# Transposing layer 1's h by SBUF-to-SBUF DMAs and 32 by 32 turns, with the last normalisation on ScalarE

### What is the reference?

```python
def _layer_norm(z, a, b, eps=0.001):
    mu = jnp.mean(z, axis=-1, keepdims=True)
    sigma = jnp.std(z, axis=-1, keepdims=True, ddof=1)
    return (z - mu) / (sigma + eps) * a + b
# x: (64, 128, 384) f32; adj: (64, 128, 128) of 0/1; two layers of W_left, W_right, W_lin (384 x 384)
adj_tri = jnp.triu(adj, k=1)
diag_mask = jnp.triu(adj, k=0) - adj_tri
h = x
for l in range(2):
    m_left = jnp.einsum('bsh,oh->bso', h, W_left[l])
    m_right = jnp.einsum('bsh,oh->bso', h, W_right[l])
    u_left = jnp.einsum('bih,bjh->bij', h, m_left) / sqrt(384)
    u_right = jnp.einsum('bih,bjh->bij', h, m_right) / sqrt(384)
    u = u_left * adj_tri + u_left * diag_mask + u_right * jnp.swapaxes(adj_tri, 1, 2)
    delta_exp_u = jnp.exp(u) * adj
    attention = delta_exp_u / (jnp.sum(delta_exp_u, axis=2, keepdims=True) + 1e-10)
    h_lin = jnp.einsum('bsh,oh->bso', h, W_lin[l]) + b_lin[l]
    h = jax.nn.relu(_layer_norm(jnp.matmul(attention, h_lin), ln_a[l], ln_b[l]))
return _layernorm(x + h, eps=1e-5)
```

### What does the change do?

In 14 of the 16 groups, 16 DMAs copy the normalised `c_sb` into `h_full` in blocks of 32 rows by 96 columns, and VectorE turns 32 by 32 squares in place. ScalarE then applies Relu in place and makes all three high parts, VectorE the three low parts. The first and the last group keep TensorE's transposes. The features of h now lie interleaved by 3 on the partitions, as those of x do, so layer 1's weights and layer 0's scales are loaded and split in that order too. The last normalisation, y_out from c_sb, moves from VectorE to ScalarE, with a shift that VectorE computes in one small instruction; GpSimd's rstd then waits for ScalarE's earlier output (`act_out`).

```diff
@@ def columns / new helpers
-        def columns(w, layer, c):
-            if layer:
-                return w[:, c * P:(c + 1) * P]
+        def columns(w, c):
             return w.rearrange("p (m c) -> p c m", c=KC)[:, c]
+        def this_shuffles(k):
+            return 0 < k < NU - 1 and not late(k) and layer_of(k + 1) == 1
+        def h_chunk(c):
+            return h_full[:, :, :].rearrange("p c i -> p (c i)")\
+                .rearrange("p (n r c) -> p c n r", c=KC, r=32)[:, c]
+        def in_rows(t):
+            return t.rearrange("p q i -> p (q i)").rearrange("p (n r) -> p n r", r=32)
@@ sync: 16 DMAs a group, SBUF to SBUF
+            def shuffle_h(k):
+                g = group_of(k + 1)
+                first = unit_of(g, 0)
+                sp.wait_ge(dve_norm, 2 * g + 2)
+                sp.wait_ge(act_norm, 2 * (first + 1))
+                need(sp, dve_tlo, 3 * k)
+                to = h_full[:, :, :].rearrange("p c i -> p (c i)").rearrange("p (q b f) -> p b q f", q=G, f=96)
+                for b in range(A):
+                    for a in range(A):
+                        sp.dma_start(to[32 * a:32 * a + 32, b],
+                                     c_sb[first % 2][32 * b:32 * b + 32, :, 96 * a:96 * a + 96])\
+                            .then_inc(d_h, 16)
@@ sync, even k, behind load_xres and load_x
+                if this_shuffles(k + 1):
+                    shuffle_h(k + 1)
                 if g is not None:
-                    sp.wait_ge(dve_out, 4 * (g + 1))
+                    sp.wait_ge(act_out, 4 * (g + 1))
                     sp.dma_start(out_g[g], y_out[:, :, :]).then_inc(d_out, 16)
@@ tensor: transposes only in the two late steps
-                if h_between:
-                    transposes(0)
                 projection(2)
                 if before:
                     context(2)
-                if h_between:
-                    transposes(1)
                 projection(3)
                 if before:
                     context(3)
-                if h_between:
-                    transposes(2)
                 projection(4)
                 projection(5)
@@ scalar, h_next: the source is the turned h_full, in place
+                        src = h_chunk(c)
+                        act.wait_ge(dve_ht, 3 * (shuffles(g) - 1) + c + 1)
-                    nc.scalar.activation(h_full[:, c, :], src[:, :], ACT.Relu,
+                    nc.scalar.activation(h_chunk(c), src, ACT.Relu,
                                          bias=b0_col[:, c:c + 1], scale=a0_col[:, c:c + 1])\
+                def h_high(c):
+                    act.wait_ge(act_h, 3 * group_of(k + 1) + c + 1)
+                    need(act, pe_u, 2 * k)
+                    nc.scalar.activation(in_rows(hT_hi[pb][:, c, :, :]), h_chunk(c), ACT.Copy)\
+                        .then_inc(act_thi, 1)
+                def final_apply(q, g):
+                    need(act, dve_fshift, g + 1)
+                    if q == 0:
+                        need(act, d_out, 16 * (g + 1))
+                    nc.scalar.activation(y_out[:, q, :], c_sb[unit_of(g, 1) % 2][:, q, 0:H], ACT.Identity,
+                                         bias=fshift[:, q:q + 1], scale=rstd[:, q:q + 1]).then_inc(act_out, 1)
@@ scalar, order in a step
+                if this_shuffles(k):
+                    h_next(0)
+                    h_high(0)
                 n_high(4)
+                if this_shuffles(k):
+                    h_next(1)
+                    h_high(1)
                 n_high(5)
+                if this_shuffles(k):
+                    h_next(2)
+                    h_high(2)
...
                     v_high(3)
+                if final is not None:
+                    for q in range(G):
+                        final_apply(q, final)
@@ vector
-                def final_apply(q, g):
...
+                def final_shift(g):
+                    need(dve, pool_rstd, g + 1)
+                    need(dve, act_out, 4 * g)
+                    nc.vector.scalar_tensor_tensor(fshift[:, :], fmv[:, :, 0], -1.0, rstd[:, :],
+                                                   ALU.mult, ALU.mult).then_inc(dve_fshift, 1)
+                def h_turn(c):
+                    if c == 0:
+                        dve.wait_ge(d_h, 16 * A * A * shuffles(group_of(k + 1)))
+                    nc.vector.transpose(h_chunk(c), h_chunk(c)).then_inc(dve_ht, 1)
@@ vector, order in a step (h_split stays behind n_low(1), n_low(2), n_low(3) where layer 0 follows)
+                if this_shuffles(k):
+                    h_turn(0)
                 n_low(3)
                 if before:
                     stats(3)
                     aggregate()
...
                 if final is not None:
-                    final_apply(0, final)
+                    final_shift(final)
...
+                if this_shuffles(k):
+                    h_turn(1)
+                    h_turn(2)
+                n_low(4)
                 if layer_of(k) == 0:
                     adj_turn()
-                n_low(4)
                 if not late(k) and before:
                     layernorm_scalars()
                     for q in range(2):
...
-                if final is not None:
-                    final_apply(1, final)
+                if this_shuffles(k):
+                    h_split(0)
                 n_low(5)
+                if this_shuffles(k):
+                    h_split(1)
+                    h_split(2)
                 if not late(k) and last_layer:
                     affine(0, normed)
                     affine(1, normed)
-                if final is not None:
-                    final_apply(2, final)
-                    final_apply(3, final)
                 if not late(k):
                     v_bias(3)
```

More of the change, by code:

```diff
@@ L101, in gnn_resnorm_kernel @@
         rstd = sb("rstd", [P, G])
+        fshift = sb("fshift", [P, G])
         def bank(name):
@@ L172, in gnn_resnorm_kernel @@
         dve_fvar = sem("dve_fvar")
-        dve_out = sem("dve_out")
+        dve_fshift = sem("dve_fshift")
+        act_out = sem("act_out")
+        d_h = sem("d_h")
+        dve_ht = sem("dve_ht")
         pool_vlo = sem("pool_vlo")
@@ L217, in x_loads, with shuffles @@
             return 16 * A * ((g + g % 2) // 2) + 16 * (1 - g % 2) if g < NG else x_loads(g - 2) + 16
-        def columns(w, layer, c):
-            if layer:
-                return w[:, c * P:(c + 1) * P]
+        def columns(w, c):
             return w.rearrange("p (m c) -> p c m", c=KC)[:, c]
+        def h_chunk(c):
[3 more added lines that the diff above has]
+            return t.rearrange("p q i -> p (q i)").rearrange("p (n r) -> p n r", r=32)
+        def shuffles(g):
+            return min(g, NG - 2)
         def high_parts(k):
-            return sum(1 if layer_of(n) else 3 for n in range(k))
+            return sum(1 if n and late(n - 1) else 3 for n in range(k))
         block = ctx.enter_context(nc.Block())
@@ L237, in load_w @@
             def load_w(i):
-                rows = "(p c) h -> p c h" if i in (1, 2) else "(c p) h -> p c h"
+                rows = "(c p) h -> p c h" if i in (0, 3) else "(p c) h -> p c h"
                 sp.dma_start(stage[i], w_src[i].rearrange(rows, p=P)).then_inc(d_w[i], 16)
@@ L281, in _ @@
             with nc.allow_non_contiguous_dma(reason="384 words, once"):
-                sp.dma_start(a0_col[:, :], ln_a[0].rearrange("(c p) -> p c", p=P)).then_inc(d_small, 16)
-                sp.dma_start(b0_col[:, :], ln_b[0].rearrange("(c p) -> p c", p=P)).then_inc(d_small, 16)
+                sp.dma_start(a0_col[:, :], ln_a[0].rearrange("(p c) -> p c", p=P)).then_inc(d_small, 16)
+                sp.dma_start(b0_col[:, :], ln_b[0].rearrange("(p c) -> p c", p=P)).then_inc(d_small, 16)
             sp.dma_start(a1_bc[:, :], ln_a[1:2].to_broadcast([P, H])).then_inc(d_small, 16)
@@ L308, in _ @@
                     load_x((k + 2) // 2 + 2)
+                if this_shuffles(k + 1):
+                    shuffle_h(k + 1)
                 if g is not None:
-                    sp.wait_ge(dve_out, 4 * (g + 1))
+                    sp.wait_ge(act_out, 4 * (g + 1))
                     sp.dma_start(out_g[g], y_out[:, :, :]).then_inc(d_out, 16)
             for q in (0, 2):
-                sp.wait_ge(dve_out, 4 * (NG - 1) + q + 2)
+                sp.wait_ge(act_out, 4 * (NG - 1) + q + 2)
                 sp.dma_start(out_g[NG - 1][:, q:q + 2, :], y_out[:, q:q + 2, :]).then_inc(d_out, 16)
@@ L332, in wlin_transposes @@
                         last = nc.tensor.transpose(wlin_bank[l][c][:, o * P:(o + 1) * P],
-                                                   columns(stage[:, o, 0:H], l, c), ident[:, :])
+                                                   columns(stage[:, o, 0:H], c), ident[:, :])
                     last.then_inc(pe_w, 1)
@@ L390, in x_transposes @@
                         last = nc.tensor.transpose(t_bank[c][:, q * P:(q + 1) * P],
```

(77 more changed lines are left out.)

### What does the profiler show before the change?

The page is one execution under the profiler, slowest core; times in us unless marked ns, Lnnn a source line. Parts: engine busy times, 40 slices in busy tenths (PEclk is TensorE's granted clock), DMA queues, the critical chain, the costliest instruction groups (busy, mean ns, idle before and its releaser), DMA issues.

```text
span 887.8 us, 13301 instructions
## 1 busy us (share of the span) xinstructions
PE 848.2 (96%) x4654; PEld 758.4 (85%) x4654; DVE 655.4 (74%) x1405; ACT 412.0 (46%) x764; POOL 391.3 (44%) x409
## 2 busy tenths in 40 slices
PE   7699999999999999999999999999999999999980
PEld 6499998889899888989888898888989888899870
DVE  3466587876778777677887767788676877757677
ACT  3345444544444554444454444545444455544440
POOL 0234343363643445363354635335364433637244
PEclk9799999999999999999999999999999999999995
DMA  8430203113040301303131130312204030120001
GB/s 242 107 84 13 48 13 107 25 38 82 13 119 13 107 13 49 83 13 110 23 82 37 47 85 13 108 24 65 55 15 117 13 107 13 39 81 1 36 0 71
DMA packets 94801, 51.31 MB, mean 58 GB/s; under 512 B 67216, under 2 KB 94480, under 8 KB 94736
## 3 DMA queue, kind: packets, MB, share of 16 engines
q1 hardware_dynamic: 94736, 50.48, 21.3%
HBM read 37.88 MB, written 12.58 MB: 57 GB/s over the span
## 4 chain that ended last, share of the span: by engine, by line
PE 81%; DVE 10%; ACT 4%; SPq 2%; issue 2%; DMA 1%; POOL 0%; POOLq 0%; DVEq 0%
PE ps_n L322 13%; PE ps_n L324 13%; PE ps_n L323 13%; PE ps_v L322 7%; PE ps_v L324 7%; PE ps_v L323 7%; PE ps_u L322 5%; PE ps_u L324 4%; PE ps_u L323 4%; PE ps_c L322 3%; PE ps_c L324 2%; PE ps_c L323 2%; DVE c_sb L758 2%; DVE shift L744 1%; PE ps_t L414 1%
## 5 line engine op out<-in xcount | busy, mean ns | idle before, releaser
L1004 POOL TENSOR_TENSOR v_lo<-vb,v_hi 128x384 fp32r<-128x384 f32 x128 | 127.3, 995 | 166.1 <-ACT v_hi L529 141.5
L718 DVE TENSOR_TENSOR n_lo<-ps_n,n_hi 128x512 fp32r<-128x512 f32 x192 | 131.8, 687 | 86.4 <-ACT n_hi L541 84.9
L541 ACT ACTIVATE n_hi<-ps_n 128x512 fp32r<-128x512 f32 x192 | 114.4, 596 | 173.6 <-PE ps_n L324 173.6
L712 DVE TENSOR_TENSOR vb<-ps_v,b_bc 128x384 f32<-128x384 f32 x128 | 71.0, 555 | 89.2 <-PE ps_v L324 61.1
L322 PE MATMUL ps_v<-wlinT_hi,hT_hi 128*128 128x384 f32 x384 | 129.7, 338 | 2.2 <-DVE wlinT_lo L673 1.9
L324 PE MATMUL ps_v<-wlinT_hi,hT_lo 128*128 128x384 f32 x384 | 129.3, 337 | 0.0
L323 PE MATMUL ps_v<-wlinT_lo,hT_hi 128*128 128x384 f32 x384 | 129.3, 337 | 0.0
L1015 POOL TENSOR_TENSOR std<-mv,half 128x4 f32<-128x4 f32 x32 | 39.2, 1226 | 203.1 <-DVE mv L733 203.1
L322 PE MATMUL ps_n<-hT_hi,wL_hi 128*128 128x512 f32 x288 | 117.1, 407 | 8.9 <-DVE n_lo L718 8.9
L529 ACT ACTIVATE v_hi<-vb 128x384 fp32r<-128x384 f32 x128 | 66.4, 520 | 115.7 <-DVE vb L712 114.4
L324 PE MATMUL ps_n<-hT_hi,wL_lo 128*128 128x512 f32 x288 | 114.3, 397 | 0.0
(11 more groups left out here) (114 smaller groups left out, 1746.1 us busy)
## 6 DMA issues: line engine op xcount, KB each, us to landing
x_in<-in_x_dram SPq DMA_DIRECT2D x60, 192.0 KB, 3.9
out_dram<-y_out SPq DMA_DIRECT2D x15, 768.0 KB, 3.7
x_res<-in_x_dram SPq DMA_DIRECT2D x14, 768.0 KB, 4.4
adj_in<-in_adj_dram SPq DMA_DIRECT2D x16, 256.0 KB, 2.8
adjT<-in_adj_dram SPq DMA_DIRECT2D x64, 64.0 KB, 2.3
x_in<-in_x_dram SPq DMA_DIRECT2D x3, 768.0 KB, 4.5
c_sb<-in_L_gnn_W_left_dram SPq DMA_DIRECT2D x2, 576.0 KB, 6.5
y_out<-in_L_gnn_W_right_dram SPq DMA_DIRECT2D x2, 576.0 KB, 8.1
```

Of the source, the lines that this page charges most:

```text
L541: nc.scalar.activation(n_hi[:, ch, :, side, :], ps_n[o % 2][:, :].rearrange("p (q i) -> p q i", q=G), ACT.Copy).then_inc(act_nhi, 1)
L712: nc.vector.tensor_tensor(vb[:, q % 2, :], ps_v[q % 2][:, 0:H], b_bc[:, layer_of(n), :], ALU.add).then_inc(dve_vb, 1)
L718: nc.vector.tensor_tensor(n_lo[:, ch, :, side, :], ps_n[o % 2][:, :].rearrange("p (q i) -> p q i", q=G), n_hi[:, ch, :, side, :].bitcast(F32),
L1004: nc.gpsimd.tensor_tensor(v_lo[n % 2][:, q, 0:H], vb[:, q % 2, :], v_hi[n % 2][:, q, 0:H].bitcast(F32), ALU.subtract)\
```

### How long did it take before?

| what | value |
|---|---|
| time, median of 3 runs | 889.28 us (889.28 to 890.53) |
| profiled execution, its own time | 889.81 us |
| its span in the profile | 887.8 us |
| granted TensorE clock, mean | 0.979 of full speed |
| PE busy | 848.2 us (96%), 4654 instructions |
| PEld (weight loads) busy | 758.4 us (85%) |
| VectorE (DVE) busy | 655.4 us (74%), 1405 instructions |
| ScalarE (ACT) busy | 412.0 us (46%), 764 instructions |
| GpSimd (POOL) busy | 391.3 us (44%), 409 instructions |
| DMA queue q1 | 94736 packets, 50.48 MB, 21.3% of 16 engines' span |
| chain that ended last | PE 81%, DVE 10%, ACT 4% |

### What did the forecast say?

It took TensorE to bound almost everywhere, but VectorE's dense odd-step stretch to decide: v_bias(3) 2.35 us late, less 0.2 to 0.4 in even steps, net +1.8 to +2.1 for 14 pairs, +25 to +29; 914 us, range 878 to 926.

### What happened to the run time?

New time over old: 1.040, so slower.

| what | before | after |
|---|---|---|
| time, median | 889.28 us | 924.9 us (924.41 to 926.09, 4 runs) |
| ratio, 95% interval | | 1.040 (1.0383 to 1.0416) |
| profiled execution, its own time | 889.81 us | 924.73 us |
| its span | 887.8 us | 922.9 us |
| granted TensorE clock, mean | 0.979 | 0.963 |

The changed kernel is 35.6 us slower. That is 2.54 us for each of the 14 pairs of steps, an odd one and the even one behind it.

The account below looks back on a forecast made before the run.

Parts of the forecast that it names:

- the transposes' 19 us: TensorE, odd steps: transposing h costs 0.45 us a chunk, 1.35 a group, 19 over 14 groups; saving not expected to show.
- VectorE's stretch grows by 2.8 us: VectorE, odd steps, n_low(2) to last v_bias, 12.03 us before: 1.87 us taken out, 4.65 put in, net 2.8 longer.
- v_bias(3) comes 2.35 late: VectorE, odd steps: stretch 2.8 us longer but able to begin only 0.45 earlier, so v_bias(3) ends about 2.35 later.
- the fast side: VectorE's chain has unseen slack, for instance scalars escaping GpSimd's two mask passes; ends near 872 us; faster given 0.22.
- n_low(5) ends near 439.1 while the scores want it at 436.9: VectorE, odd steps: last n_low, behind a split and two more turns, ends near 439.1; scores could want it at 436.9.
- the delay passes through GpSimd to context(0): GpSimd's list from v_low(3) to e_low(0) hangs behind v_bias(3), so the 2.35 us pass on to TensorE at context(0).
- The 27 waits of 9.9 us: TensorE at context(0), kernel before: already waits for e_low 27 times for 9.9 us, given as support for the delay passing on.
- even steps win back 0.2 to 0.4: Even steps: VectorE loses four applications and small n_low stalls go, worth 0.2 to 0.4 us.
- the DMAs are out of the way and ScalarE has room: DMAs start near 410.8, 0.48 us an issue, out by 419, some 10 us before the first turn; ScalarE has room.

### Why was the prediction right, and where its terms were off?

The prediction said slower, 914 us with a range of 878 to 926; it is 924.9 us. The main cause of the outcome is that in the 14 odd steps VectorE's in-order list between n_low(2) and the last v_bias grew from 12.03 to 14.94 us. That makes n_low(5) late for the scores (TensorE waits 2.54 us a pair there, 0.26 before) and v_bias(3) late for GpSimd's chain, which makes e_low late for context(0) (1.92 us for 0.36 where the clock stays full). With the order of VectorE's list alone changed, the same work took 914.7 us (v_bias(3) ahead of the last two splits), 910.4 (n_low(5) and v_bias(3) ahead of all three splits) and 909.6 (adj_turn ahead of the last two turns, so that GpSimd's mask passes no longer run beside VectorE's centring). No run takes all 35.6 us back: that the rest has the same cause is read from the trace, where the waits of a pair add up to 2.50 of the 2.54 us.

The working gave +25 to +29 us and the kernel lost 35.6; 924.9 lies 1.1 us inside the upper end of the range. The forecast's own terms, 2.35 us less 0.2 to 0.4, make 1.95 to 2.15 a pair and not 1.8 to 2.1, and its 914 us stands at the low end of even that.

**That the transposes' 19 us would not be seen.** Right, and shown: the kernel before, with its transposes simply left out, took 881.08 us for 890.07, so 9.0 us is all that freeing TensorE could give, even with no work put in their place. The changed kernel gave those back and 35.6 us more.

**That VectorE's stretch grows by 2.8 us and v_bias(3) comes 2.35 late.** The stretch grew by 2.91, and counted from n_low(0) of the same step v_bias(3) ends 2.46 later (20.14 for 17.68). The total came out near, but the make-up did not, and that is luck in part. The turns and splits were priced well: they stand 0.75 to 0.78 us apart, where 0.75 to 0.83 was forecast. What was not priced is that moving adj_turn behind n_low(4) puts GpSimd's two mask passes beside the centring, which took 2.27 us for 1.14; the small operations ahead of it took 0.65 less in turn (1.39 for 2.04). These 0.48 net stood in no term, and small gaps that closed elsewhere in the stretch, some 0.3 in all, hid most of them. With adj_turn put ahead of the last two turns, the centring took 1.14 and the kernel 909.58 us. The prediction named the masks only as a chance for the fast side, with scalars that escape them. Two of the three scalars did escape, and the centring met the masks in their place.

**That n_low(5) ends near 439.1 while the scores want it at 436.9.** A wait of 2.2 us was forecast there, 2.35 was measured at the matmul. Most of it, 1.35, is the time of the transposes come back as a wait.

**That the delay passes through GpSimd to context(0).** Right: of the two waits this is the one at context(0), and counted from n_low(0), e_low(0) ended 2.50 later (28.48 for 25.98). With v_bias(3) moved ahead of the last two splits TensorE's wait there fell from 16.4 us to 3.8 us over the run, and the kernel took 914.68 us. The 27 waits of 9.9 us that the forecast read as a sign that nothing was slack there stood at the weight loads alone, 0.36 us each: in the kernel before no matmul of the context products stood idle for e_low.

**That even steps win back 0.2 to 0.4.** This step missed. TensorE's small waits for n_low in even steps were 0.22 us each before (2.9 us over 13) and 0.24 after (3.1 over 13). The four passes of the last normalisation that left VectorE stood behind the operations that those waits hang on, so taking them out freed time that nothing waited for. This, the chain's 0.15 (2.50 for 2.35) and the 0.05 to 0.15 by which the forecast's sum falls short of its own terms separate 1.8 to 2.1 a pair from 2.54, and +25 to +29 from +35.6, to within 0.1 us a pair.

**That the DMAs are out of the way and ScalarE has room.** The first holds: without the transfers the kernel took 925.01 us. Their issue took 10.25 us for 16, not 7.7, and still ended 8.2 us ahead of the first turn (435.40 and 443.57). The second holds in the changed kernel as it stands but is tight: with VectorE's turns left out the time fell by 3.4 us only, to 921.55, since n_high(4) then waited behind ScalarE's Relu and copy of chunk 0, 1.9 us that now run without a gap. The last normalisation on ScalarE was not tried alone, so that it costs nothing is not shown; in the trace the exponent behind it starts after 0.72 us of idle and is released by VectorE, and nothing there points to a cost.

### What carries over to other kernels?

An engine at 74% busy can be the next limit behind one at 96%: read how dense its list is in the stretch that must end in time, and test what the bottleneck's relief is worth by leaving the work out with nothing in its place. When work moves to an engine that works in order, price what stands behind it in the list, and put what other engines wait for (here n_low and v_bias) ahead of what is needed only in the next step. Before passes change places, look up which pass of GpSimd each one releases and what VectorE will be running then.

### What did the runs show of the hardware?

**VectorE and GpSimd hold each other up by the pass.** Beside a mask pass of 1.3 us, a VectorE operation on 128 by 4 elements took 1.10 us for 0.16, and two centring passes 2.27 for 1.14. With the order changed so that v_low met VectorE's splits, GpSimd's pass took 2.39 us, where it takes 0.87 elsewhere. The n_low passes, which read one operand from PSUM, took 0.67 to 0.70 us even where GpSimd worked all along beside them. The Trainium skill, "SBUF — State Buffer", section "SBUF: two separate sides", says that the pair of ports which both engines share is an exclusive lock, taken for a whole instruction by a VectorE operation with two SBUF inputs against a GpSimd one that reads SBUF. The trace agrees: the VectorE passes named here that took longer all have two SBUF inputs. The same section says that engine ports and DMA ports cannot contend, and the run without the transfers, 925.01 us against 924.9, agrees.

**After a wait of TensorE of 2.10 to 2.35 us its clock can fall, and that can be free or not.** In the changed kernel the granted clock fell after the wait at the scores (2.35 us at the matmul) in 10 of 14 pairs. With the turns left out the wait was 2.10 us and it fell in all 14 (mean clock 0.956). In TensorE's timeline of a pair of the changed kernel where it fell, the matmuls are 0.21 us apart, where they are 0.12 at full clock (1.2 GHz for 2.4), for about 3 us; then comes the start of the scores in the two pairs that follow, whose clock did not fall:

```profile
343.85 0.58 PE L357 MATMUL ps_u<-n_hi,hT_hi 128*128 128x256 f32 x1 [2.35 <-DVE n_lo L764]
...
344.65 0.41 PE L357 MATMUL ps_u<-n_hi,hT_hi 128*128 128x256 f32 x1
344.86 0.41 PE L358 MATMUL ps_u<-n_lo,hT_hi 128*128 128x256 f32 x1
...
398.74 0.38 PE L357 MATMUL ps_u<-n_hi,hT_hi 128*128 128x256 f32 x1 [2.34 <-DVE n_lo L764]
...
453.68 0.39 PE L357 MATMUL ps_u<-n_hi,hT_hi 128*128 128x256 f32 x1 [2.35 <-DVE n_lo L764]
```

It cost nothing there. The pair that begins with the slow scores is 54.89 us long (343.85 to 398.74), the one behind it, at full clock, 54.94 (398.74 to 453.68). The 24 score matmuls of a pair take 4.2 to 4.5 us where the clock fell and 3.0 where it did not, but they only eat into the wait for e_low, which is 1.49 us at the matmul where the clock stays full. With v_bias(3) moved forward that wait was gone and the clock still fell in 10 of 14 pairs (mean 0.962), so there it showed: a pair was 54.2 to 54.3 us long where it fell and 53.6 to 53.7 where it did not. In the two variants with a shorter wait at the scores, 1.6 us at the matmul with n_low(5) ahead of all splits and 1.2 with adj_turn ahead of the last two turns, the mean clock was 0.981 and the mean score matmul 282 to 287 ns, as before, for 300 to 304.

**Passes over h interleaved by 3 are dearer on ScalarE as well.** The Relu took 1078 ns for 778 (its source was PSUM before and is SBUF now, so the step is not alone in this), the copy to the high part 901 for 632; on VectorE the low part took 862 for 692.
